# Two-layer graph and mixture-of-experts kernel: SyncE's large loads in pieces, 71 tiles, part A of five batches, eight result buffers

**Trace summary.** How to read it: one execution, slowest core, us unless ns; L and a number is a source line. 1 busy time by engine, 2 the same in 40 slices (tenths; PEclk the granted TensorE clock), 3 DMA queues, 4 the chain that set the end, 5 groups by cost and what they waited for, 6 DMA issues and landing times.

```text
span 946.6 us, 18238 instructions
## 1 busy us (share of the span) xinstructions
PE 752.7 (80%) x5170; PEld 558.9 (59%) x5170; DVE 720.5 (76%) x2284; ACT 458.5 (48%) x1039; POOL 572.9 (61%) x548
## 2 busy tenths in 40 slices
PE   3999999933674988965689999974679999999580
PEld 2656566523563876754345555543569899999460
DVE  5578888887575796867667888667869899999477
ACT  5255455232443564634426555642446666666340
POOL 0004777777777577775200677777777778878371
PEclk9999999975798799987799999995689999999795
DMA  9676887217139276552678897624123833236718
GB/s 352 270 307 229 297 302 268 71 48 228 55 99 181 79 223 209 152 185 80 254 273 299 312 341 259 246 76 117 68 66 93 183 88 92 84 89 216 309 43 319
DMA packets 96749, 176.54 MB, mean 186 GB/s; under 512 B 14096, under 2 KB 61200, under 8 KB 94608
## 3 DMA queue, kind: packets, MB, share of 16 engines
q1 hardware_dynamic: 78096, 135.24, 42.8%
q0 software_dynamic: 17408, 35.95, 11.1%
q10 hardware_dynamic: 1152, 4.19, 1.1%
HBM read 122.57 MB, written 52.76 MB: 185 GB/s over the span
## 4 chain that ended last, share of the span: by engine, by line
PE 30%; POOL 29%; DVE 12%; issue 11%; DMA 9%; ACT 5%; SPq 2%; ACTq 0%; DVEq 0%; POOLq 0%
POOL yq L1301 20%; PE bank L648 15%; POOL zq L1290 9%; ACT z L431 4%; DMA zrb<-zq 3%; PE bank L632 3%; DMA yq<-adj,zrb 3%; PE bank L802 2%; PE bank L793 2%; PE bank L688 2%; PE bank L678 2%; DMA yin<-yq 2%; PE bank L617 1%; DMA adj<-yq 1%; DVE adj L1247 1%
## 5 line engine op out<-in xcount | busy, mean ns | idle before, releaser
L1290 POOL DMA_INDIRECT zq<-zrow,idx x256 | 260.3, 1017 | 235.3 <-DVE tid L1087 156.7
L1301 POOL DMA_INDIRECT yq<-adj,zrb x288 | 312.3, 1085 | 117.5 <-issue 82.0
L648 PE MATMUL bank<-adj,h 128*128 128x512 f32 x512 | 240.2, 605 | 1.0 <-DVE h L985 1.0
L566 ACT ACTIVATE adj<-bank,b1tab 128x256 f32<-128x256 f32 x432 | 173.8, 473 | 118.1 <-PE bank L793 118.0
L793 PE MATMUL bank<-adj,w1mem 128*128 128x256 f16 x1296 | 176.9, 285 | 22.5 <-DVE adj L1230 22.5
L802 PE MATMUL bank<-adj,w2mem 128*128 128x256 f16 x1296 | 172.6, 280 | 0.3 <-DVE adj L1239 0.2
L793 PEld LDWEIGHTS bank<-adj,w1mem 128*128 x1296 | 125.9, 102 | 39.1 <-issue 23.3
L1239 DVE TENSOR_TENSOR adj<-adj 128x512 f16<-128x512 f32 (+1 forms) x144 | 138.5, 962 | 4.9
L648 PEld LDWEIGHTS bank<-adj,h 128*128 128x128 f32 x512 | 91.8, 193 | 84.7 <-issue 76.3
L802 PEld LDWEIGHTS bank<-adj,w2mem 128*128 x1296 | 130.3, 101 | 17.8 <-issue 0.7
L1247 DVE TENSOR_SCALAR adj<-bank,zrb 128x128 f32<-128x128 f32 x288 | 87.2, 344 | 51.5 <-DMA yq<-adj,zrb 43.8
(11 more groups left out here) (189 smaller groups left out, 815.1 us busy)
## 6 DMA issues: line engine op xcount, KB each, us to landing
adj<-in_adj_dram SPq DMA_DIRECT2D x64, 1024.0 KB, 9.1
zrb<-zq SPq DMA_DIRECT2D x144, 130.0 KB, 2.2
yin<-yq SPq DMA_DIRECT2D x9, 1024.0 KB, 8.8
xs<-x SPq DMA_DIRECT2D x16, 512.0 KB, 5.3
xin<-xs SPq DMA_DIRECT2D x10, 512.0 KB, 5.4
adj<-yq SPq DMA_DIRECT2D x5, 1024.0 KB, 11.5
yq<-adj,zrb POOLq DMA_INDIRECT x288
zq<-adj SPq DMA_DIRECT2D x32, 130.0 KB, 5.4
```

The costliest lines, as they stand in the source:

```text
L566: ins = act.activation(stage[l].h32[k][:, 256 * c:256 * c + 256], hid_ps[k][c // 2][:, 256 * (c % 2):256 * (c % 2) + 256], ACT.Gelu, bias= ...
L648: ins = pe.matmul(acc[hf][:, :], h[j][:, t, 0:D], adjs[(b + l) % 2][:, t, 512 * hf:512 * hf + 512], start=(t == 0), stop=(t == T - 1))
L1290: pool.indirect_dma_start(out=zq[l], out_offset=bass.IndirectOffsetOnAxis(ap=idx[b % 2][:, t, k:k + 1], axis=0), in_=zrow[b % 2][:, t, k, ...
L1301: pool.indirect_dma_start(out=yq[l], out_offset=bass.IndirectOffsetOnAxis(ap=zr[i % ZRING][:, s, D:D + 1].bitcast(u32), axis=0), in_=stage ...
```

**Timings so far.**

- median of 3 runs: 951.42 us (951.17 to 953.13)
- the profiled execution: 948.59 us, span 946.6 us
- busy share of the span: PE 80%, DVE 76%, POOL 61%, PEld 59%, ACT 48%
- DMA: 176.54 MB, mean 186 GB/s
- chain that ended last, by engine: PE 30%, POOL 29%, DVE 12%, issue 11%, DMA 9%
- chain, costliest lines: POOL `yq` L1301 20%, PE `bank` L648 15%, POOL `zq` L1290 9%

**Computes.**

```python
x = x + gnn0(layernorm(x), adj)    # h = x W^T + b; hp = leaky_relu(adj h); gate(x, hp) mixes the two
x = x + ffn0(layernorm(x))         # top 2 of 8 experts, hidden size 256, gelu, weights by softmax
x = x + gnn1(layernorm(x), adj)    # h = x W^T + b; prelu(adj h)
x = x + ffn1(x)                    # top 2 of 8 experts, hidden size 512, gelu, weights by softmax
```

**Change tried.** Three constants change: 71 tiles in place of 72, part A of 5 batches and 32 tiles in place of 6 and 40, and 8 result buffers in place of 4 (four of them in `dif`, so the last sum uses `h[0]` for it). SyncE's loads for the following stage, and the stores of padding rows, were issued in groups at a few tiles; now one piece goes out behind the rows of each tile. The results for the graph stage and for the last sum are loaded in halves. The semaphores of the last sum are split in one for all rows and one for each results buffer. The core of the diff:

```diff
-NTILES = -(-((NTOK * TOPK + E * (TILE - 1)) // TILE) // 8) * 8
+NTILES = (NTOK * TOPK + E * (TILE - 1)) // TILE
...
-EARLY_B = 6
+EARLY_B = 5
...
-NEXT_HI, NEXT_B1, NEXT_LN = 24, 46, 66
-ZRING, YRING = 12, 4
-ROUNDS = NTILES // ZRING
+NEXT_HI, NEXT_B1, NEXT_LN = 32, 46, 62
+ZRING, YRING = 12, 8
...
-                self.ye = [piece(6144 + 256 * i, 6400 + 256 * i).rearrange("p (s f) -> p s f", s=HALVES)
-                           for i in range(YRING)]
+                self.ye = [a.rearrange("p (s f) -> p s f", s=HALVES) for a in
+                           [piece(6144 + 256 * i, 6400 + 256 * i) for i in range(4)]
+                           + [alias(dif, 256 * i, 256 * i + 256) for i in range(4)]]
...
-                sp.dma_start(xlast[b], xs_v[1][b * P:(b + 1) * P, :, :]).then_inc(f_in[k], 16)
-                sp.dma_start(ylast[k], yq_v[1][b * P:(b + 1) * P, :, :, :]).then_inc(f_in[k], 16)
+                sp.dma_start(ylast[k][:, t:t + T // 2, :, :], yq_v[1][b * P:(b + 1) * P, t:t + T // 2, :, :])\
+                    .then_inc(f_y[k], 16)
...
                 else:
-                    load_x(1, 1)
                     tiles_back(0, NTILES)
...
-            def write_pads(l):
-                y = LY[l]
-                sp.wait_ge(s_late, 3 * (l + 1))
-                sp.wait_ge(y.pad_built, 2)
-                first = numbers(padtab, 0, SPARE - TILE, mybir.EngineType.SP)
-                for e in range(E):
-                    sp.dma_start(zq[l][ds(first[e], TILE), :].rearrange("(s p) f -> p s f", p=P),
-                                 padrow[l][:, e, :, :]).then_inc(y.pads, 16)
-                for k in range(NSPARE):
-                    sp.dma_start(zq[l][SPARE + k * TILE:SPARE + (k + 1) * TILE, :].rearrange("(s p) f -> p s f", p=P),
-                                 padrow[l][:, E + k, :, :]).then_inc(y.pads, 16)
-
             def experts(l):
                 y = LY[l]
                 sp.wait_ge(s_early, 2 * (l + 1))
                 for j in range(2):
-                    sp.wait_ge(y.scat[j], sent(EARLY_B - 2 + j))
+                    sp.wait_ge(y.scat[j], sent(max(b for b in range(EARLY_B) if b % 2 == j)))
                 for i in range(NTILES):
                     if i == ZRING:
                         store_x3(l, NB - 1)
                         sp.wait_ge(y.lg_ready, NB)
                         sp.wait_ge(y.zl, ZL_ALL * NB)
-                        if l == 0:
-                            load_weights(1, 1)
-                    if i == 24:
-                        write_pads(l)
+                        sp.wait_ge(s_late, 3 * (l + 1))
+                        sp.wait_ge(y.pad_built, 2)
+                        first = numbers(padtab, 0, SPARE - TILE, mybir.EngineType.SP)
                     if i == EARLY:
                         sp.wait_ge(y.pads, 16 * PADS)
                         for j in range(2):
                             sp.wait_ge(y.scat[j], sent(NB - 2 + j))
-                        if l == 0:
-                            load_weights(1, 0)
-                    if l == 0 and i in (44, 48, 52, 56):
-                        load_adj(1, 0, ((i - 44) // 4,))
                     if i == CLEAR + ZRING:
                         tiles_back(l, CLEAR)
-                        x3_all_stored(l)
-                        if l == 0:
-                            load_x(1, 0)
-                        else:
-                            for b in range(EARLY_B):
-                                load_last(b)
                     if i % 8 == 0:
                         row = numbers(start, i, ZROWS - TILE, mybir.EngineType.SP)
                     if i >= ZRING:
...
                     sp.dma_start(zr[i % ZRING], zq[l][ds(row[i % 8], TILE), :].rearrange("(s p) f -> p s f", p=P))\
                         .then_inc(zr_in[i % ZRING], 16)
+                    k = i - ZRING
+                    if 0 <= k < PADS:
+                        at = first[k] if k < E else SPARE + (k - E) * TILE
+                        sp.dma_start(zq[l][ds(at, TILE), :].rearrange("(s p) f -> p s f", p=P),
+                                     padrow[l][:, k, :, :]).then_inc(y.pads, 16)
+                    if l == 0:
+                        k = i - ZRING - PADS
+                        if 0 <= k < E:
+                            load_weight(1, E // 2 + k // 2, k % 2)
+                        if E <= k < 2 * E:
+                            load_weight(1, (k - E) // 2, k % 2)
+                        k = i - ZRING - PADS - 2 * E
+                        if 0 <= k < 2 * T and k % 2 == 0:
+                            load_first_adj(k // 2)
+                        if k == 1:
+                            x3_all_stored(0)
+                            load_rows(1, 0)
+                        if k == 3:
+                            load_rows(1, 1)
+                        if i in (CLEAR + ZRING, CLEAR + ZRING + 1):
+                            load_results(0, i - CLEAR - ZRING)
+                        if i in (NTILES - 2, NTILES - 1):
+                            load_results(1, i - NTILES + 2)
+                    else:
+                        k = i - ZRING - PADS
+                        if k == 0:
+                            x3_all_stored(1)
+                        if 0 <= k < 3 * NB and k % 3 == 0:
+                            b = k // 3
+                            sp.dma_start(xlast[b], xs_v[1][b * P:(b + 1) * P, :, :]).then_inc(f_x, 16)
+                        k = i - CLEAR - ZRING
+                        if 0 <= k < 2 * EARLY_B:
+                            load_last(*divmod(k, 2))
+
...
             tiles_back(1, NTILES)
             for b in range(EARLY_B, NB):
-                load_last(b)
+                load_last(b, 0)
+                load_last(b, 1)
         @block.scalar
```

More of the change, by code:

```diff
@@ L49 @@
 LATE = NTILES - EARLY
-NEXT_HI, NEXT_B1, NEXT_LN = 24, 46, 66
-ZRING, YRING = 12, 4
-ROUNDS = NTILES // ZRING
-assert EARLY % 8 == 0 and EARLY <= EARLY_B * NODES * TOPK // TILE - (E - 1) and NTILES % ZRING == 0
+NEXT_HI, NEXT_B1, NEXT_LN = 32, 46, 62
+ZRING, YRING = 12, 8
+assert EARLY % 8 == 0 and EARLY <= EARLY_B * NODES * TOPK // TILE - (E - 1)
 _WIDTHS = [
@@ L181, in moe_gnn @@
         xlast = [alias(a, 0, 1024).rearrange("p (t d) -> p t d", t=T) for a in
-                 (xin[0], xin[1], xc[0], xc[1], n1[0], n1[1], dif, z)]
+                 (xin[0], xin[1], xc[0], xc[1], n1[0], n1[1], h[0], z)]
         ylast = [a.rearrange("p (t k d) -> p t k d", t=T, k=TOPK) for a in
@@ L191, in moe_gnn @@
         gt = yflat[:, 256:512].rearrange("p (e k) -> p e k", e=E)
-        le, le2 = yflat[:, 512:1024], yflat[:, 1024:1536]
-        tzero, tdone = yflat[:, 1536:1536 + 2 * E], yflat[:, 1568:1568 + E + 1]
-        trow = yflat[:, 1600:1600 + 2 * LATE]
+        le, le2 = (yflat[:, a:a + 2 * E * LATE] for a in (512, 1152))
+        tzero, tdone = yflat[:, 1792:1792 + 2 * E], yflat[:, 1808:1808 + E + 1]
+        trow = yflat[:, 1824:1824 + 2 * LATE]
         bank = [ctx.enter_context(nc.psum_tensor(f"bank{i}", [P, 512], f32)) for i in range(8)]
@@ L237, in moe_gnn, with uses @@
         zr_in, y_st = [sem(f"zr_in{i}") for i in range(ZRING)], [sem(f"y_st{i}") for i in range(ZRING)]
-        f_in, f_sum, f_out = [sem(f"f_in{i}") for i in range(len(ylast))], sem("f_sum"), sem("f_out")
+        f_x, f_y = sem("f_x"), [sem(f"f_y{i}") for i in range(len(ylast))]
+        f_sum, f_out = sem("f_sum"), sem("f_out")
+        def uses(l, i):
+            return l * len(range(i % ZRING, NTILES, ZRING)) + i // ZRING + 1
         def back(l, i):
-            return 32 * (ROUNDS * l + i // ZRING + 1)
+            return 32 * uses(l, i)
         def arrived(l, i):
-            return 16 * (ROUNDS * l + i // ZRING + 1)
+            return 16 * uses(l, i)
         def sent(b):
@@ L257, in numbers @@
             _, v = nc.values_load_multi_w_load_instructions(
-                table[0:1, first:first + 8], engines=[engine], min_val=0, max_val=most,
+                table[0:1, first:min(first + 8, table.shape[1])], engines=[engine], min_val=0, max_val=most,
                 skip_runtime_bounds_check_because="the tables are written with their minimum with this value")
@@ L300, in _, with load_rows @@
             sp.dma_start(par[:, :], params).then_inc(s_par, 16)
-            def load_x(l, b):
+            def load_rows(l, b):
                 y, j = LY[l], b % 2
@@ L307, in load_x, with load_results, load_adj @@
                 sp.dma_start(xin[j][:, :, :], src[b * P:(b + 1) * P, :, :]).then_inc(y.x_in[j], 16)
+            def load_results(b, part):
+                y, t = LY[1], part * T // 2
+                if b >= 1 and part == 0:
+                    sp.wait_ge(y.bn[0], BN1_ALL[1] * (b - 1) + Y_ADDED)
+                sp.dma_start(yin[:, t:t + T // 2, :, :], yq_v[0][b * P:(b + 1) * P, t:t + T // 2, :, :])\
+                    .then_inc(y.x_in[b % 2], 16)
+            def load_x(l, b):
+                load_rows(l, b)
                 if l == 1:
```

(30 more changed lines are left out.)

**Effect.** Change in run time: -3.0%.

The changed kernel takes 921.58 us (median of 4 runs, 920.6 to 925.57) against 951.29 us for the kernel before (946.09 to 953.13, 4 runs). The ratio is 0.9704, with a 95% interval of 0.9656 to 0.9752. In the profiled executions the span falls from 946.6 to 919.1 us, by 27.5 us.

A forecast was written before the change was run, and what follows sets the result against it. GpSimd's scatters were taken to bound layer 0's experts, TensorE layer 1's. Gains of 16.5 us in layer 0 and 19 us in layer 1 (10, 2, 4 and 3) took 951.4 to 916 us, 8 in 10 between 906 and 930.

The forecast's parts named there:

- the head start: Start of layer 1's results: eight result buffers let TensorE go on while GpSimd still sends tokens, for about 4 us.
- the group of loads in layer 1: Layer 1's experts: nine megabytes in one burst delay a tile's rows; spreading regains 10 us, some 2 more from the clock.
- the tail: End of the kernel: keeps its size, as three result loads of 1 MB replace two of 1.5 MB.
- Layer 0, forecast 16.5 us: Layer 0's experts: GpSimd's scatter sets the pace; 14 of 19 us of stalls given back, one tile less 2.5 us.
- The tile less: Both expert phases: 71 tiles instead of 72 save 2.5 us in layer 0 and 3 us in layer 1.
- Both stalls: Layer 0's experts, 19 us: the weights-and-pads burst near 299.65 us, and VectorE's and ScalarE's first-norm work near 430 us.
- TensorE's pace in layer 1: Layer 1's experts: TensorE is busy for 58.4 of 60 us, about 3.06 us a tile.
- The other side: Expert phases: each piece of some 20 MB holds up the pace, about 48 us, giving 964 us; slower given 0.04.

**Why the prediction held in its sum and missed in some of its terms.**

**The main cause** is that SyncE's large loads no longer stand in one group ahead of the tiles' row loads, above all the 9.4 MB that layer 1 loads for the last sum. With these loads and the padding stores grouped again, at the tiles of before, and 71 tiles, five early batches, eight buffers and even the sizes of the single loads kept, the kernel took 947.3 us, 0.3% below the kernel before. Its span was 23.5 us above the changed kernel's; 16.4 of them lay in layer 1's results, where GpSimd waited 15.3 us at one place. In the traces, GpSimd's waits for results fell from 35.5 to 2.4 us. A load of a tile's rows that took 22.09 us, and for which TensorE waited 10.2 us, has no counterpart. The Trainium skill, "DMA: Bandwidth & Descriptors", section "Queues, rings and completion order", says that each DMA engine consumes the descriptors of SyncE's queue in ring order; the 22.09 us that a 130 KB load took to arrive behind the group, where 2.2 us is the median in the kernel before, agree with it.

**The sum.** I forecast 916 us, 35.4 less; measured were 29.7 less. Direction and range held; the gain was 16% smaller than forecast. In the two traces the gain is 27.5 us, and it differs from the forecast by five terms, which partly made up for each other: the head start's 4 us did not come, longer scatters in layer 1 took 3.7 us, and the stretches ahead of the two layers' first results were 2.3 and 2.6 us longer; against that, the group of loads in layer 1 and the tail gave 1.9 and 2.3 us more than forecast.

**Layer 0, forecast 16.5 us.** I took GpSimd's 1.27 us per scatter as the pace there, with 19 us of stalls, and gave back 14 of them and one tile. The stage became 16.6 us shorter. The waits fell from 21.0 to 1.8 us; as each wait stands in the place of the usual 0.3 us, that is 15.9 us of lost time. The tile less adds 2.5 us by its two scatters, and the scatters, 1.00 us on average instead of 0.99, take 1.8 us back. Both stalls lay where I had put them, 9.5 us of waits from 310 to 324 us and 8.5 us from 434 to 445 us. With eight buffers but grouped loads 5.6 us of the first remain and 0.8 us of the second. With the loads spread but four buffers nothing of the first remains, and 4.1 us of the second, near 420 us. So each half of the change works on the stall that I had given to it, though the eight buffers shorten the first as well. The first result of the layer came 2.3 us later, and the results that layer 1's graph stage waits for had landed 14.6 us earlier (461.3 instead of 475.9 us). The late start comes from a slower run of the stages before; I have not traced it further.

**The group of loads in layer 1, forecast 12 us.** The waits there fell from 14.5 to 0.6 us, 13.9 us. Right in mechanism and nearly in size. The one tile less is 3 us by the tile's length and was not measured by itself.

**TensorE's pace in layer 1, 3.06 us a tile.** This step held: with 4 of TensorE's 30 instructions a tile left out, the kernel took 902.8 us (one run), 18.8 us less, though GpSimd did not wait in either kernel.

**The head start, forecast 4 us from four more result buffers at the beginning of layer 1: this step failed.** The rows it rested on showed TensorE idle for 5 of 20 us, but GpSimd in the same row was busy for 15.4 of 20, which is all it can be with 0.3 us between scatters. TensorE does run ahead: with eight buffers VectorE delivered the last tile 10.4 us earlier than with four, and GpSimd issued the last scatter 0.8 us earlier. GpSimd cannot make up the lag with which it begins, since its scatters are lengthened by VectorE's SBUF-to-SBUF operations and fall into step with them: its second scatter of a tile comes 13.2 us behind VectorE's result at the 11th tile and still 13.2 us behind it at the 51st. With four buffers it is 7.1 us at both, and less in the last tiles. With VectorE's subtraction left out (one run) the average scatter fell from 1.21 to 1.07 us, the lag melted to 1.9 us, GpSimd waited for tiles 36 times, and its last scatter came at 886.9 instead of 899.8 us.

**Longer scatters took back part of the gain.** In layer 1 the average scatter grew from 1.18 to 1.21 us, 3.7 us in 142 of them, so the stage fell by 13.1 us and not by the 16.9 that the waits and the tile give. From the landing of the results that layer 1's graph stage waits for to the first result of layer 1's experts passed 225.0 us instead of 222.4. What costs these 2.6 us is open; the token sends behind 600 us average 1.09 us instead of 1.06, but with four result buffers they average 1.05 us and the stretch is still 224.5 us.

**The tail, forecast unchanged, fell by 2.3 us.** I counted bytes and forgot the adds. VectorE finishes its last tile 14 us before GpSimd's last scatter and does sums of the early batches in that time. The share of the buffers in this is 5.1 us: with four of them in the changed kernel, 24.4 us passed from the last scatter to the end, and 19.3 with eight. In the kernel before it was 21.6, with one batch less in the tail. That part of the four extra buffers, and 3.2 us in layer 0, less 2.7 us in layer 1's own stage, make up nearly all of their measured 5.9 us. That this is not far from the 4 us that I had put down for the head start is luck.

**Eight buffers alone** in the kernel before brought nothing (ratio 0.999, 0.9972 to 1.0009): layer 1's first result came 3.5 us earlier, and the group of loads took that again. The spreading was the precondition.

**The other side**, that each piece holds up the pace by its own transfer, for 964 us, did not happen: GpSimd waited 2.4 us in both layers together, and TensorE works 60 of 60 us in the middle of layer 1.

Left open: the price of the fifth against the sixth early batch and that of the tile less were not measured by themselves, nor which of layer 0's groups cost most. There the grouped kernel also puts back the tiles at which layer 1's weights and first norm are worked on, so its 3.7 us in layer 0's results belong to both. The size of a piece was not varied either.

**What to carry to other kernels.**

Spread a large prefetch, piece by piece, behind the small loads that feed the running stage. The same pieces in groups cost 23.5 us here, most of it at one group of 9.4 MB, and a ring of buffers behind the blocked load doesn't cover for it. Before an engine's idle time is counted as a gain, look at who has the longest queue in the same row: a head start for any other engine comes back only where later work, here the last sum, can fill it. A queue that never waits is not yet the pace of the stage, since the length of its own instructions may depend on a neighbour.

**What the runs showed of the hardware.**

GpSimd's indirect scatter of 128 rows is 0.96 us with 0.30 us to the next. It is longer where it begins during VectorE's subtraction of two SBUF operands (1.22 us) or its cast (0.68 us), by about what is left of that operation 0.12 us after the scatter's start: 1.56 us with 0.72 us of a subtraction ahead, 1.43 us with 0.60 us of a cast ahead, 0.96 us with 0.13 us ahead. Where it begins within 0.03 us after the start of a cast it is not lengthened, and the cast takes 0.75 us. Counted so, 141 of the 142 scatters of layer 1 in the changed kernel come out within 0.06 us, also those of up to 1.97 us beside the adds of the last sum. Leaving out the subtraction lowered the mean from 1.21 to 1.07 us. The Trainium skill, "SBUF — State Buffer", section "Who interferes with whom", says that VectorE and GpSimd share one pair of SBUF ports as an exclusive lock, which copies and casts take in a 2-port mode and operations with two SBUF inputs take against GpSimd's reads, and its section "SBUF: two separate sides" that during an operation in a 2-port mode GpSimd cannot write the descriptors of its DMAs. The lengthened scatters agree with it, though no run separates the descriptors from the reading of the indices. What I had not expected is the steady step: 1.56, 1.43, 0.96 and 0.95 us over two tiles of 3.06 us, in the kernel before as well, and 0.96 and 1.14 us over one when the tile is shorter, so that a queue with no waits at all still followed another engine's pace.
